# Attention kernel: maxima slots placed by a written table, and SyncE's first stores of the attention stage ahead of its first load

## The diff under test

- `SLOTS` says for each unit how many slots follow its first part and how many its second; `spread()` reads it. Before, the places were worked out from the units' columns. The turn of the output becomes the last slot of a step (19, was 18), and `HEAD` goes from 4 to 5.
- The new maxima of columns 0 to 511 are turned into a row at unit 2 (was 3), the others at unit 9 as before.
- SyncE issues the stores of the first two of the four last pieces of q and k before it issues the loads of quad 1, and the stores of the other two behind them. Before, all four came behind the loads.
- TensorE's wait for the last four turned pieces (they lie in banks 6 and 7) stood before the first step; it now stands at the first use of ring bank 6, which is the second slot of that step.
- In `Turner.scalar`, which the projection runs too, the wait for the store that last read the buffer `part` stands before the copy into `part`, no longer before the two activations into `full`.

```diff
-HEAD = 4
-TURN_R, NRED = 18, NMAX + 1
+HEAD = 5
+TURN_R, NRED = 19, NMAX + 1
...
+SLOTS = [(1, 1), (0, 1), (1, 1), (0, 1), (1, 1), (0, 2), (1, 1), (0, 2), (0, 1), (2, 0), (2, 0), (1, 0)]
+
 def spread():
-    out, done, cols = [], 0, [unit_cols(u)[1] for u in range(NU)]
-    for u in range(NU):
-        at = [sum(cols[:u]) + cols[u] * (j + 1) / 2 for j in range(2)]
-        for a in at:
-            upto = round(NRED * a / sum(cols))
-            out.append(range(done, upto))
-            done = upto
+    out, done = [], 0
+    for unit in SLOTS:
+        for n in unit:
+            out.append(range(done, done + n))
+            done += n
+    assert done == NRED
     return out
...
-ROWS_U = [after_slot(slot_of_end(end) + 2) for end in (END0, END1)]
-ROWS_Q = [slot_at(slot_of_end(end))[0] for end in (END0, END1)]
+def rows_quad(c, end):
+    r = slot_of_end(end)
+    return slot_at(r)[0] - all(r not in SPREAD[k] for k in range(2 * ROWS_U[c]))
+
+ROWS_U = [2, 9]
+ROWS_Q = [rows_quad(c, end) for c, end in enumerate((END0, END1))]
...
-HEAD_ROWS = int(HEAD > END0)
+HEAD_ROWS = 0
...
@@ Turner.scalar
         act.wait_ge(self.qk_lo, n - 1 + self.LO0)
-        act.wait_ge(self.qk_store[par], (n >> 1) * 32 + self.STORE0)
         for x in range(2):
...
         act.wait_ge(self.qk_full, 2 * n + 2 + self.FULL0)
+        act.wait_ge(self.qk_store[par], (n >> 1) * 32 + self.STORE0)
         act.activation(self.part[0][par][:, :, :], self.full[par][:, :, :], ACT.Copy).then_inc(self.qk_hi, 1)
...
@@ attend_stage, sync
+                for k in range(2):
+                    turner.sync(sp, *turner.last_pair(k))
                 quad_in.load(sp, 1, 1, qT[1], kT[1])
-                for k in range(turner.UP):
+                for k in range(2, turner.UP):
                     turner.sync(sp, *turner.last_pair(k))
...
@@ attend_stage, tensor, bank_free
+                        if at % RING == HRING:
+
+                            pe.wait_ge(turner.qk_full, turner.UP * TILES + turner.FULL0)
                         return
...
@@ attend_stage, tensor, before the first step
-                pe.wait_ge(turner.qk_full, turner.UP * TILES + turner.FULL0)
```

More of the change, by code:

```diff
@@ L119, in has_unit @@
     return left < FIRST if u < NU1 else left >= 1
+SLOTS = [(1, 1), (0, 1), (1, 1), (0, 1), (1, 1), (0, 2), (1, 1), (0, 2), (0, 1), (2, 0), (2, 0), (1, 0)]
 def spread():
-    out, done, cols = [], 0, [unit_cols(u)[1] for u in range(NU)]
-    for u in range(NU):
-        at = [sum(cols[:u]) + cols[u] * (j + 1) / 2 for j in range(2)]
-        for a in at:
-            upto = round(NRED * a / sum(cols))
-            out.append(range(done, upto))
-            done = upto
+    out, done = [], 0
[4 more added lines that the diff above has]
+    assert done == NRED
     return out
 SPREAD = spread()
-assert SPREAD[-1].stop == NRED
-def after_slot(r):
-    return min(NU - 1, next((u for u in range(1, NU) if SPREAD[2 * u - 1].stop > r), NU - 1))
-ROWS_U = [after_slot(slot_of_end(end) + 2) for end in (END0, END1)]
-ROWS_Q = [slot_at(slot_of_end(end))[0] for end in (END0, END1)]
+def rows_quad(c, end):
[3 more added lines that the diff above has]
+ROWS_Q = [rows_quad(c, end) for c, end in enumerate((END0, END1))]
+assert ROWS_Q == [1, 1]
 assert ROWS_U[0] != ROWS_U[1]
-HEAD_ROWS = int(HEAD > END0)
+HEAD_ROWS = 0
 U_TAKE1 = NU1 - 1 + LAG
```

## The computation

```python
xn = layernorm(x)
q, k, v = split(clip(xn @ w_qkv.T, -8, 8), 3)
q, k = layer_norm(q, q_ln_w, q_ln_b), layer_norm(k, k_ln_w, k_ln_b)
scores = q @ k.T * HEAD_DIM ** -0.5 + slope[h] * (k_pos - q_pos)   # causal: -inf above the diagonal
s = (softmax(scores) @ v) @ w_out.T
g = silu(xn @ W.T + bias + sum_n scale * w_n * (xn @ A_n.T) @ B_n.T)
out = x + s * g
```

## Where the time went without the edit

| | before |
|---|---|
| median of 3 runs | 803.78 us (802.12 to 804.06) |
| profiled execution, its time | 803.93 us |
| its span in the trace | 802.2 us |
| PE busy | 745.1 us (93%) |
| DVE busy | 571.1 us (71%) |
| ACT busy | 435.1 us (54%) |
| q1 DMA queue, share of 16 engines | 43.4% |

### Profiler output for the unedited kernel

The page is one execution under the profiler, slowest core; times in us unless marked ns, Lnnn a source line. Parts: engine busy times, 40 slices in busy tenths (PEclk is TensorE's granted clock), DMA queues, the critical chain, the costliest instruction groups (busy, mean ns, idle before and its releaser), DMA issues. The chain is left out here.

```text
span 802.2 us, 16730 instructions
## 1 busy us (share of the span) xinstructions
PE 745.1 (93%) x5263; PEld 452.6 (56%) x5263; DVE 571.1 (71%) x1085; ACT 435.1 (54%) x906; POOL 153.7 (19%) x247
## 2 busy tenths in 40 slices
PE   3899999999982899999999999999999999988998
PEld 3688888888860444444444444444444444432786
DVE  1566566656652898898898898888889889851465
ACT  3213343343332276777677677677667767677342
POOL 4001121221222012212212211211211211211220
PEclk8799999999995699999999999999999999999899
DMA  9402332322867075257347347427526635010344
GB/s 292 180 27 82 116 107 91 131 92 79 148 160 154 17 92 94 41 70 96 47 58 100 50 50 100 64 37 99 69 42 88 80 47 76 3 54 1 105 157 157
DMA packets 44738, 71.24 MB, mean 89 GB/s; under 512 B 10372, under 2 KB 27988, under 8 KB 44652
## 3 DMA queue, kind: packets, MB, share of 16 engines
q1 hardware_dynamic: 44636, 67.60, 43.4%
q0 software_dynamic: 64, 3.15, 0.9%
HBM read 47.46 MB, written 24.12 MB: 89 GB/s over the span
## 5 line engine op out<-in xcount | busy, mean ns | idle before, releaser
L1179 DVE TENSOR_REDUCE top<-psum 128x1 f32<-128x512 f32 (+3 forms) x608 | 360.2, 653 | 60.4 <-PE psum L1025 43.2
L970 ACT ACTIVATE prob<-psum 128x512 f32<-128x512 f32 (+1 forms) x512 | 258.0, 577 | 117.8 <-PE psum L1060 117.1
L1039 PE MATMUL psum<-kT,qT 60*128 60x512 f32 (+3 forms) x768 | 176.7, 414 | 22.4 <-ACT full L327 16.1
L1077 PE MATMUL psum<-prob,vq 128*32 128x512 f32 (+3 forms) x1536 | 163.6, 498 | 3.7 <-POOL prob L920 1.3
L1060 PE MATMUL psum<-qT,kT 63*128 63x512 f32 (+3 forms) x768 | 162.3, 415 | 2.8 <-ACT prob L970 0.8
L920 POOL TENSOR_SCALAR_AFFINE_SELECT prob<-prob 128x512 f32<-128x512 f32 x128 | 81.6, 637 | 391.2 <-ACT prob L970 212.8
L1060 PEld LDWEIGHTS psum<-qT,kT 63*128 63x128 f32 x768 | 77.3, 185 | 126.4 <-ACT prob L970 73.4
L1039 PEld LDWEIGHTS psum<-kT,qT 60*128 60x128 f32 x768 | 92.2, 192 | 75.3 <-DVE top L1179 32.0
L334 POOL TENSOR_TENSOR part<-full,part 128x512 fp32r<-128x512 f32 x32 | 41.3, 1290 | 203.3 <-ACT part L330 203.3
L1025 PE MATMUL psum<-mask_k,mask_q 64*128 64x128 bf16 (+1 forms) x704 | 79.1, 273 | 1.2 <-PEq L488 1.2
L647 PE MATMUL psum<-wt_hi,xT_hi 128*128 128x512 f32 x256 | 73.1, 407 | 1.2 <-DVE wt_lo L730 1.2
(11 more groups left out here) (92 smaller groups left out, 578.8 us busy)
## 6 DMA issues: line engine op xcount, KB each, us to landing
kT<-k_scratch SPq DMA_DIRECT2D x96, 128.0 KB
qT<-q_scratch SPq DMA_DIRECT2D x96, 128.0 KB
q_scratch<-part SPq DMA_DIRECT2D x32, 256.0 KB, 2.2
k_scratch<-part SPq DMA_DIRECT2D x32, 256.0 KB, 2.2
xt<-_attn_hidden_states_dram SPq DMA_DIRECT2D x16, 256.0 KB, 2.8
xc<-_attn_hidden_states_dram SPq DMA_DIRECT2D x16, 256.0 KB, 2.8
out_dram<-y SPq DMA_DIRECT2D x16, 256.0 KB, 2.0
kT<-alibi_scratch SPq DMA_DIRECT2D x32, 96.0 KB
```

The source lines that it names most:

```text
L970: act.activation(prob[u % NPROB][:, 2 * j + g, 0:w], src[:, 0:w], ACT.Exp).then_inc(exp_done, 1)
L1039: mm = pe.matmul(banks[g][:, x * w:(x + 1) * w], qT[s][rows, p, qb * P:(qb + 1) * P], kT[s][rows, p, kc * CW:kc * CW + w], start=not sever ...
L1077: mm = pe.matmul(out_t[32 * h:32 * h + 32, q0 - CW * c:q0 - CW * c + w], vq[s][:, kb, h, :], prob[u % NPROB][:, h, 0:w], start=(u == first ...
L1179: v.tensor_reduce(dst, src, AX.X, ALU.max).then_inc(red_done, 1)
```

## Forecast, written ahead of the run

The prediction took TensorE to bound the attention's steady part, so reordering gave 0 and only the start gained: 803.8 - 15 + 1 = 789.8, leaning to 789.5 us, range 784.5 to 795.

## On the chip

Faster: a run takes 4.5% less time than it did.

| | before | after |
|---|---|---|
| median | 803.79 us (802.12 to 804.06, 4 runs) | 767.85 us (764.99 to 779.25, 4 runs) |
| ratio to before, 95% interval | | 0.9545 (0.9499 to 0.9592) |
| span of the profiled execution | 802.2 us | 777.5 us |
| one full step of the attention | 29.26 us | 26.92 us |

The change is faster by 4.5%, about 36 us, and outside the range given.

The account below looks back on a forecast made before the run.

Parts of the forecast that it names:

- The step that failed: Attention's steady part: TensorE is the limit, so reordering its slots gives 0, give or take 3 us.
- The start: Turn from projection to attention: two stores ahead of quad 1's loads save 15 us, of which 1 us is lost again.
- TensorE's 16.1 us wait: Turn from projection to attention: TensorE's one standstill, for ScalarE's turned pieces, claimed to go, leaving 1 us of waiting.
- The mis-sized terms: At the start: 1 us of waiting stays, and 1 us is lost to later quad 1 loads and maxima rows.
- The 1 us of waiting for VectorE: At the start: TensorE needs the last pieces after two more slots, about 1.2 us each on VectorE; 1 us stays.
- the maxima's rows: At the start: the first rows queue behind quad 1's later loads, landing about when TensorE wants them; 1 us lost.
- The clock: At the start: the halved clock, 0.50, may fall less, recover sooner or stay low; 0, give or take 2 us.
- The way to end slower: Full attention steps: slot pairs wait on VectorE in each of 15, over 1 us a step; 806 us, slower 0.04.

## Review

### Why the prediction was wrong

**The main cause of the 36 us is the order of the slots, which shortens each full step of the attention from 29.26 to 26.92 us.** With the new order alone, and the old start, the kernel took 775.64 us (ratio 0.9666) with a step of 26.91 us; with the new start alone it took 795.44 us (ratio 0.9911) with a step of 29.27 us.

**The step that failed: "TensorE is the limit: from 400 to 700 us it is busy 296.04 of 300 us ... so at most the idle 4 us of each 300 can be won there".** The forecast put the reordering at 0, give or take 3 us; it gave 28 us by the medians. Busy time was taken for work that no order can shorten. A pair of matmuls on the two halves of TensorE takes 0.51 us for 512 columns when both start together and up to 0.93 us when one waits for its PSUM bank, and all of it counts as busy. In a full step the 48 matmuls of the maxima kept their mean, 398 and 399 ns, and their busy time fell from 10.8 to 9.4 us; all 248 matmuls were busy 28.89 us before and 26.92 us after. The waits stood in the trace of before. VectorE was idle 4.3 us of each 29.25 us step, 3.8 of them in waits for TensorE's products, 1.1 of these for the output's turn. The weight loads of the maxima's scores had 3.2 us of idle time ahead of them in the step, against 1.7 after.

**What in the order does it.** No single item. In the old kernel, moving the output's turn to the last slot alone took 0.50 us off the step, five slots instead of four ahead of the first step (with the new row a unit earlier) took 0.68 us off alone, and the two together with the new start 1.3 us. The table's places for units 8 to 11, one slot, two, two and the turn where the formula had three, none, two and one, took another 0.68 us off, and its places for units 3, 5 and 7, behind the product with v rather than ahead of it, the last 0.35. In all eight kernels measured VectorE's own work stays at 24.5 to 24.9 us a step, and what shrinks is its idle time, from 4.3 to 2.3 us. The reading that fits is that VectorE and TensorE pace each other by handing banks over. Which of the two is fuller in real work isn't shown: TensorE is busy 26.92 of the 26.92 us of the new step, and no run made the work of either smaller or larger. Whether five slots ahead help by shifting the pieces or by the earlier row wasn't parted.

**The start: the mechanism was right, the size too large.** The forecast was that the stores of two pieces ahead of the loads end TensorE's 16.1 us wait and give 14 us in all. The wait is gone (0.7 us is left) and the first mark in the attention comes 10.7 us earlier; with the new start alone it was 9.6 us in the trace and 8 us by the medians. The mis-sized terms are what came in place of it, put at 2 us. The 1 us of waiting for VectorE in them rested on about 1.2 us a slot, which by the row it came from (nine half slots in 5.00 us) is 1.1; that isn't what was off. From 180 to 280 us TensorE waited 16.1 us for ScalarE and 4.1 for VectorE before. After, it waits 9.8 us: 7.1 for VectorE, 2.0 for the maxima's rows, which SyncE issues behind quad 1's loads as forecast, and 0.7 for ScalarE. So the waits are 10.4 us shorter in all, which is about what the first mark gained. The clock was put at 0, give or take 2 us. The granted clock was 0.50 (1.2 GHz) from 241.3 us for 34.1 us before and from 240.7 us for 27.3 us after, so it did recover sooner. But before, TensorE had stood still up to 254.76 us, for the first 13.5 of these 34.1 us, and after it had work from the start of the stretch. What the clock gave or took isn't parted from the waits for VectorE.

**The way to end slower didn't come.** It was that pairs of slots wait on VectorE in each step, over 1 us a step. The table has two slots in a row in four places, and the step still fell by 2.34 us; VectorE's longest run of maxima without a wait, in the steps compared, grew from 6.1 to 13.4 us.

**What was given back.** Fourteen steps of 2.34 us and the start make 43 us; 36 were measured. In the profiled execution after, three steps were 9.4, 7.5 and 1.5 us longer than the rest. The first two hold waits of 5.4 and 5.8 us where TensorE's loop jumps back, for which the profile shows no other engine, and the mean clock around them was 0.79 and 0.74; the third holds one of 1.3 us in the middle of a step. That such waits also make up what the medians miss is likely and not shown.

### What to carry to other kernels

A TensorE that is 98% busy needn't be full when its matmuls run in pairs on half of the rows: compare the busy time of a group with its count times the time of one undisturbed pair, and look at which other engine stands idle waiting for it. Where two engines hand a ring of buffers to each other in a fixed order, the order alone can be worth much (here 8% of the step). Look for places where one of them runs dry, and judge each placement by the length of one full step in the trace, since the median hid the 7 and 9.5 us that two of these kernels should have gained by their steps.

### What the runs showed of the hardware

- In the kernel before, the instruction queue moved nothing from 380 to 600 us, though TensorE's loop jumped back there more than once and no wait followed. In the kernel after, it moved 17 packets, 0.28 MB, in the same stretch, with waits of 5.4 and 5.8 us at the jumps. The Trainium skill, "Runtime: NRT & Kernel Launch", in the section on instruction fetch mechanics, says that a taken branch whose target isn't in the window held forces a fetch before execution can go on. The waits at the jump agree with that. Where the loop jumped back with no packet and no wait, it looks as if its code was still held, three steps with about 740 matmuls and as many weight loads; no trace shows what is held, and what decides it stayed open.
- One such wait costs more than its length. Of 9.4 us by which the longest step grew, 5.4 were the wait, and behind it the granted clock was 0.50 (1.2 GHz) from 439 to 448.5 us, with TensorE busy all of that time.
- Two matmuls of 512 columns on the two halves of TensorE's rows took 0.51 us when they started together and 0.93 us when the second came late, and the profile shows TensorE busy throughout.
